# Context values and attended values as three passes of rounded halves; the context's values behind the second query block

## The chip, the cores and the metric

The kernel runs as one program on the 8 cores of one Trainium2 chip, each core with 2 of the 16 batch entries. Nothing is exchanged between cores. The metric is the device time in microseconds (us) of the slowest core. A core has five engines with queues of their own: PE (TensorE, matrix products), DVE (VectorE), ACT (ScalarE), POOL (GpSimd) and SP (SyncE, which issues the loads here). They meet only at semaphores.

## The reference

One decoder layer on `x` (16 x 64 x 512) with a context of 16 x 64 x 512, in fp32:

```
x = layernorm(x + autocorrelation_mix(x))            # FFT correlation, top 6 lags, softmax, shifted sum
q = x Wq.T (16 heads of 96);  k, v = [context; x] Wk.T, Wv.T (4 heads of 96)
p = softmax(q k.T / sqrt(96))                         # 64 queries, 128 keys per batch entry
x = layernorm(x + concat(p v) Wo.T)
x = layernorm(x + ffn(x))                             # gate/up/down with rank-2 additions, hidden 1376
```

Four query heads share one head of keys and values. Such a set is called a head group here, `v` = 0 to 3.

## The kernel before

A core holds ROWS = 128 rows (BC = 2 batch entries of 64). Activations lie transposed, as KD = 4 chunks of 128 features by 128 rows. The order of work on every engine is written out by hand, one instruction stream per engine; there is no scheduler. The first part (to about 24 us) is the autocorrelation and the first layer norm. Then comes attention:

- PE computes the own keys (`project_t(kown, ...)`), the context's values (`context_values`, L264, four fp32 products of 128x384 into bank 7), four turns of the rows (L420), `score(0)`, `queries(1)`, and the own values (`own_values`, L270). Then it goes through the head groups: `turn_probs(v)` (L359) transposes the probabilities PX into bank 3, `score(v)` makes the scores of a group, `queries(v)` projects the queries of the next, `attend(v)` (L367) multiplies the turned probabilities with the values, and `project_out` and `finish_out` multiply with Wo.
- DVE, for each group: `row_max(v)` (L808), `normalise(v)` (L815: reciprocal rc, then the product PX), `probs_out(v)` (L823: the turned probabilities from bank 3 to PT), `heads_hi(v)` (L835: attended values rounded into OTH) and `heads_lo(v)` (L846: what the rounding left, OTL).
- ACT, for each group: the copies of the queries (L598), the rounded WOH (L592) and the four exponentials (L610); the copies of values into VB (L622 for the context, L632 for the own rows) stand among them.
- POOL: what the rounding of each weight left (WVL, X1L, WOL, W13L).

Where both factors are split, a product of fp32 numbers is made in three passes, hi*hi + hi*lo + lo*hi, on the type float32r ("rounded halves"). The own values and the output projection are made so; the context's values and `attend` are plain fp32. In the trace's rows both types are written f32 on PE.

The attention loop on DVE is this list:

```
row_max(0)  normalise(0)  probs_out(0)  row_max(1)  normalise(1)  heads_hi(0)
row_max(2)  probs_out(1)  heads_lo(0)   normalise(2) heads_hi(1)
row_max(3)  probs_out(2)  heads_lo(1)   normalise(3) heads_hi(2)
probs_out(3) heads_lo(2)  heads_hi(3)   heads_lo(3)
```

Of the kernel before, what the change touches and what calls it, by code (L numbers as in the profile page):

```python
# [14 lines left out]
P = 128  # L15
# [63 lines left out]
def decoder_layer(nc, xT, ctxT, wkT, wvT, wqT, woT, w13, w2T, a13, b13, a2, b2, fwd_even, fwd_odd, inv_even, inv_odd, consts, out):  # L79
    ctx = ExitStack()  # L80
    with ctx:
        def sb(name, shape, dt=F32):
            return ctx.enter_context(nc.sbuf_tensor(name, [P] + shape, dt))
# [4 lines left out]
        def sem(name):  # L88
            return ctx.enter_context(nc.semaphore(name))
# [50 lines left out]
        X1N = XT  # L140
        KC, VB = sb("KC", [KV, 2 * BC, S]), sb("VB", [BC, KV * HD])
        QC = sb("QC", [2, BC, G, S])
        nb, sm, rc = sb("nb", [2, 4]), sb("sm", [2, 4]), sb("rc", [2, 4])
        PX, PT, OTH = sb("PX", [2, 4, P]), sb("PT", [2, 4, P]), sb("OTH", [2, CH, ROWS], F32R)
# [4 lines left out]
        queries_mem, probs_mem, turned_mem = (t[:].rearrange(f"p {d} -> p ({d})") for t, d in ((QC, "a b g s"), (PX, "a u r"), (PT, "a u r")))  # L149
        UNUSED = [queries_mem[:, 0:D], queries_mem[:, D:2 * D], X1T[:].rearrange("p k r -> p (k r)"), probs_mem[:, 0:D],  # L150
                  VB[:].rearrange("p b f -> p (b f)"), probs_mem[:, D:2 * D], turned_mem[:, 0:D]]

        bk = [bank(f"bank{i}") for i in range(8)]

        xspec, corr_b, turned, wspec, even_b, odd_b, kproj, kown, vproj = bk[0:2], bk[2:4], [bk[4], bk[3]], [bk[5], bk[0]], bk[2], bk[1], bk[6], bk[5], bk[7]
        var_b, rstd_b, x1r_b = bk[3], bk[3], bk[4]
# [18 lines left out]
            sem("ones_set"), sem("diag_done"), sem("rstd_ps"), sem("x1n_out"), sem("x1r_ps"), sem("x1r_out"))  # L175
        kx_ps, vx_ps, kx_out, vx_out = sem("kx_ps"), sem("vx_ps"), sem("kx_out"), sem("vx_out")
        q_ps, q_out, s_ps, max_ready, exped, p_normed = (
            sem("q_ps"), sem("q_out"), sem("s_ps"), sem("max_ready"), sem("exped"), sem("p_normed"))
        pt_ps, pt_out, pv_ps, ot_hi, ot_lo, wo_ps = sem("pt_ps"), sem("pt_out"), sem("pv_ps"), sem("ot_hi"), sem("ot_lo"), sem("wo_ps")
        wv_hi, wv_lo, x1_hi, x1_lo = sem("wv_hi"), sem("wv_lo"), sem("x1_hi"), sem("x1_lo")  # L180
# [12 lines left out]
        def _(sp):  # L193
# [23 lines left out]
            load("w2", W2[:], w2T)  # L217
            sp.wait_ge(vx_ps, 1)
            load("a2", A2[:], a2.unsqueeze(0).to_broadcast([P, R, 4, FQ]))
# [6 lines left out]
        def _(pe):  # L226
# [36 lines left out]

            def context_values(ks):  # L264
                for k in ks:
                    ins = pe.matmul(vproj[:, 0:KV * HD], CTX[:, k, :], WV[:, k, :], start=k == 0, stop=k == KD - 1)  # L266
                if k == KD - 1:
                    ins.then_inc(vc_ps, 1)

            def own_values(ks):  # L270

                for k in ks:
                    pe.matmul(vproj[:, 0:KV * HD], X1H[:, k, :], WVH[:, k, :], start=k == 0, stop=False)
                    pe.matmul(vproj[:, 0:KV * HD], X1H[:, k, :], WVL[:, k, :], start=False, stop=False)
                    ins = pe.matmul(vproj[:, 0:KV * HD], X1L[:, k, :], WVH[:, k, :], start=False, stop=k == KD - 1)
                if k == KD - 1:
                    ins.then_inc(vx_ps, 1)

# [80 lines left out]
            def turn_probs(v):  # L359
                pe.wait_ge(p_normed, v + 1)  # L360
                if v >= 1:
                    pe.wait_ge(pt_out, v)
                for u in range(4):
                    ins = pe.transpose(pt_b[:, u * P:(u + 1) * P], PX[:, v % 2, u, :], EYE)  # L364
                ins.then_inc(pt_ps, 1)

            def attend(v):  # L367
                pe.wait_ge(pt_out, v + 1)
                pe.wait_ge(kx_out, 2)
                if v == 2:  # L370
                    pe.wait_ge(ot_lo, 1)
                for b in range(BC):
                    ins = pe.matmul(pv_b[v][0:HD, b * 2 * P:(b + 1) * 2 * P], VB[:, b, v * HD:(v + 1) * HD],  # L373
                                    PT[:, v % 2, 2 * b:2 * b + 2, :].rearrange("p a b -> p (a b)"), start=True, stop=True)
                ins.then_inc(pv_ps, 1)
# [40 lines left out]
            project_t(kown, WK, X1N, kx_ps, range(CH), x1n_out)  # L416
            pe.wait_ge(loaded["wv"], 16)
            context_values(range(KD))
            for k in range(KD):
# [15 lines left out]
            turn_probs(1)
# [96 lines left out]
        def _(act):  # L532
# [186 lines left out]
        def _(dve):  # L719
# [282 lines left out]
```

## Time and profile before

| what | value |
|---|---|
| time, median of 3 runs | 83.36 us (83.06 to 90.9) |
| time of the profiled execution | 83.28 us |
| its span on the slowest core (core 4) | 81.5 us; the 8 cores 79.4 to 81.5 |
| PE busy | 72.0 us, 88% |
| DVE busy | 45.1 us, 55% |
| ACT busy | 39.0 us, 48% |
| POOL busy | 32.7 us, 40% |
| mean granted clock of PE on the 8 cores | 0.978 to 0.995 |
| loads | 14.25 MB; the 16 DMA engines are busy until about 48 us |

The span is the time from the first to the last instruction of a core; 1.78 us of the time lie around it. Busy time is the sum of what an engine's instructions cover; matrix products overlap, so a busy PE need not be at its peak. A row of a timeline names an instruction or a run of like ones (x4), its start, its length and, in brackets, how long its engine stood idle before it and what ended that.

### The profile page before, as it was taken

The numbers are of one execution on the slowest core, as the hardware profiler recorded it, in microseconds if no ns is written. First come the engines' busy times: TensorE is split into PE (matmuls) and PEld (weight loads), VectorE is DVE, ScalarE is ACT, GpSimd is POOL, SyncE is SP. The second block draws the span as 40 slices with busy tenths as digits, with TensorE's granted clock in tenths as the row PEclk, the third lists the DMA queues.
The fourth block names the chain that finished last, engine by engine and source line by source line (L and its number), as shares of the span: only waits on it lengthen the run. The fifth ranks groups of instructions, "written<-read, shape, count | busy, mean of one in ns | idle before, by whom it ended". The sixth has DMA issues, their size and how long they took to land.

```text
span 81.5 us, 1330 instructions; the slowest of 8 cores (79.4 to 81.5 us)
## 1 busy us (share of the span) xinstructions
PE 72.0 (88%) x472; PEld 60.3 (74%) x473; DVE 45.1 (55%) x122; ACT 39.0 (48%) x106; POOL 32.7 (40%) x25
## 2 busy tenths in 40 slices
PE   4996999889899999999979999999999999999200
PEld 1285958779889859999959969789976777788000
DVE  1210079563308402226187988999967616999940
ACT  6001337114057296999796799980005236551000
POOL 2000020305179707905915917999900204470020
PEclk9999999999999999999999999999999999999975
DMA  0978999999999999999989870000000000000003
GB/s 21 266 127 276 324 306 336 339 329 353 338 314 355 350 347 335 307 336 338 264 218 243 188 209 32 0 0 8 0 0 0 0 0 0 8 0 0 0 0 129
DMA packets 4002, 14.25 MB, mean 175 GB/s; under 512 B 1052, under 2 KB 1564, under 8 KB 3740
## 3 DMA queue, kind: packets, MB, share of 16 engines
q1 hardware_dynamic: 3852, 14.04, 56.1%
q10 hardware_dynamic: 144, 0.13, 0.5%
q8 instruction: 4, 0.07, 0.3%
q14 instruction: 2, 0.02, 0.1%
HBM read 13.77 MB, written 0.26 MB: 172 GB/s over the span
## 4 chain that ended last, share of the span: by engine, by line
PE 51%; DVE 22%; issue 11%; DMA 6%; ACT 2%; POOL 2%; SPq 1%; POOLq 1%; DVEq 1%
PE bank L252 14%; DMA FT<-in_fwd_odd 6%; PE bank L482 6%; PE bank L355 5%; DVE OTL L852 4%; PE bank L266 3%; DVE PT L827 2%; PE bank L486 2%; DVE OTH L843 2%; DVE OTL L850 2%; POOL PA L714 2%; PE bank L282 2%; PE bank L378 2%; PE bank L236 1%; PE bank L320 1%
## 5 line engine op out<-in xcount | busy, mean ns | idle before, releaser
L702 POOL TENSOR_TENSOR WOL<-WO,WOH 128x1536 fp32r<-128x1536 f32 x4 | 13.8, 3454 | 10.9 <-ACT WOH L596 10.9
L252 PE MATMUL bank<-XT,WQ 128*128 128x128 f32 x72 | 8.5, 275 | 0.0
L252 PEld LDWEIGHTS bank<-XT,WQ 128*128 128x128 f32 x72 | 8.3, 192 | 0.0
L282 PE MATMUL bank<-BUSY 128*128 128x512 bf16 x23 | 6.9, 455 | 1.3 <-DVE BUSY L748 1.2
L683 POOL TENSOR_TENSOR RSTD<-vh,CONSTS 128x1 f32<-128x1 f32 x3 | 1.7, 555 | 12.1 <-DVE vh L741 9.9
L378 PE MATMUL bank<-WOH,OTH 128*128 128x256 f32 x24 | 6.3, 298 | 0.0
L705 POOL TENSOR_TENSOR W13L<-W,WKVR 128x688 fp32r<-128x688 f32 (+1 forms) x2 | 6.3, 3146 | 0.0
L614 ACT ACTIVATE bank<-bank,nb 128x128 f32<-128x128 f32 x16 | 5.4, 337 | 1.8 <-DVE nb L812 1.8
L812 DVE TENSOR_REDUCE nb<-bank 128x4 f32<-128x512 f32 x4 | 2.8, 692 | 5.9 <-PE bank L355 5.9
L596 ACT ACTIVATE WOH<-WO 128x1536 fp32r<-128x1536 f32 x4 | 5.9, 1484 | 0.1
L378 PE MATMUL bank<-WOL,OTH 128*128 128x256 f32 x24 | 5.8, 280 | 0.0
L282 PEld LDWEIGHTS bank<-BUSY 128*128 128x128 bf16 x24 | 2.5, 111 | 4.2 <-issue 1.4
L378 PE MATMUL bank<-WOH,OTL 128*128 128x256 f32 x24 | 5.4, 285 | 0.1
L714 POOL TENSOR_TENSOR PA<-Hb,A 128x344 f32<-128x344 f32 x3 | 3.4, 1136 | 4.8 <-DVE Hb L914 4.8
L355 PE MATMUL bank<-KC,QC 96*128 96x128 f32 x32 | 4.4, 279 | 0.5 <-ACT QC L606 0.4
L355 PEld LDWEIGHTS bank<-KC,QC 96*128 96x128 f32 x32 | 3.9, 191 | 0.9 <-issue 0.9
L378 PEld LDWEIGHTS bank<-WOH,OTH 128*128 128x128 f32 x24 | 4.3, 190 | 0.3 <-issue 0.2
L378 PEld LDWEIGHTS bank<-WOL,OTH 128*128 128x128 f32 x24 | 4.2, 188 | 0.0
L373 PE MATMUL bank<-PT,VB 128*96 128x256 f32 x16 | 4.2, 384 | 0.0
L378 PEld LDWEIGHTS bank<-WOH,OTL 128*128 128x128 f32 x24 | 3.9, 189 | 0.3 <-DVE OTL L852 0.3
L678 POOL MEMSET XS<- 1x128 f32 x1 | 0.2, 195 | 9.7 <-ACT XS L551 9.7
L827 DVE COPY PT<-bank 128x512 f32<-128x512 f32 x4 | 2.7, 687 | 2.1 <-PE bank L364 2.0
(181 smaller groups left out, 171.8 us busy)
## 6 DMA issues: line engine op xcount, KB each, us to landing
WQ<-in_wqT SPq DMA_DIRECT2D x4, 768.0 KB, 13.7
WO<-in_woT SPq DMA_DIRECT2D x4, 768.0 KB, 21.8
W<-in_w SPq DMA_DIRECT2D x1, 1376.0 KB, 12.0
A<-in_a SPq DMA_DIRECT2D x1, 1376.0 KB, 12.3
WKV<-in_wkT SPq DMA_DIRECT2D x1, 768.0 KB, 8.0
WKV<-in_wvT SPq DMA_DIRECT2D x1, 768.0 KB, 9.7
W<-in_w2T SPq DMA_DIRECT2D x1, 768.0 KB, 13.4
B<-in_b SPq DMA_DIRECT2D x1, 512.0 KB, 13.2
```

The lines of the kernel that those rows point to most:

```text
L252: ins = pe.matmul(dst[:, m * P:(m + 1) * P], wts[:, k, m * P:(m + 1) * P], act[:, k, :], start=i == 0, stop=i == KD - 1)
L282: pe.matmul(dst[:], BUSY[:, 0:P], BUSY[:], start=True, stop=True)
L355: ins = pe.matmul(s_b[v % 2][:, u * P:(u + 1) * P], q, KC[0:HD, v, 2 * b:2 * b + 2].rearrange("p a b -> p (a b)"), start=True, stop=True)
L373: ins = pe.matmul(pv_b[v][0:HD, b * 2 * P:(b + 1) * 2 * P], VB[:, b, v * HD:(v + 1) * HD], PT[:, v % 2, 2 * b:2 * b + 2, :].rearrange("p a ...
L378: return pe.matmul(wo_acc[n][:, 0:HALF], heads[:, v % 2, m, :], wts[:, v, m, n * HALF:(n + 1) * HALF], start=start, stop=stop)
L482: pe.matmul(b[:, 0:FQ], rows[:], wts[:, q, w, :], start=i == 0, stop=False)
L596: act.activation(WOH[:, v], WO[:, v], ACT.Copy).then_inc(wo_hi, 1)
L614: ins = act.activation(s_b[v % 2][:, u * P:(u + 1) * P], s_b[v % 2][:, u * P:(u + 1) * P], ACT.Exp, bias=nb[:, v % 2, u:u + 1], accum_out= ...
L702: pool.tensor_tensor(WOL[:, v], WO[:, v], WOH[:, v].bitcast(F32), ALU.subtract).then_inc(wo_lo, 1)
L705: pool.tensor_tensor(W13L[:, q], W13[:, q], W13H[:, q].bitcast(F32), ALU.subtract).then_inc(w13_lo, 1)
L714: pool.tensor_tensor(PA[:, q % 2, :], Hb[:, q, :], A2[:, 1, q, :], ALU.mult).then_inc(low_prods, 1)
L827: dve.tensor_copy(PT[:, v % 2], pt_b[:].rearrange("p (u r) -> p u r", u=4)).then_inc(pt_out, 1)
```

## The change

`values(dst, hi, lo, done)` takes the place of `context_values` and `own_values`: both value products are made in three passes. For the context this needs CTXH (a rounded copy on ACT) and CTXL (a difference on POOL). The context's product moves from behind the own keys to behind the own values, after `queries(1)`; the own values go to bank 6, the context's stay in bank 7. The values are kept as VBH (ACT copies) and VBL (four differences on DVE, `values_lo`, behind `row_max(1)`). The turned probabilities are kept as PTH and PTL: `probs_out` gets a second DVE instruction that waits for the first. `attend` makes six products instead of two. Two POOL memsets clear the pads of VBH and VBL. The load of A2 waits for the context's product in place of the own one.

```diff
-        KC, VB = sb("KC", [KV, 2 * BC, S]), sb("VB", [BC, KV * HD])
+        KC = sb("KC", [KV, 2 * BC, S])
+        VBH, VBL = sb("VBH", [BC, KV * HD + HPC], F32R), sb("VBL", [BC, KV * HD + HPC], F32R)
+        CTXH, CTXL = sb("CTXH", [KD, ROWS], F32R), sb("CTXL", [KD, ROWS], F32R)
...
-            sp.wait_ge(vx_ps, 1)
+            sp.wait_ge(vc_ps, 1)
             load("a2", A2[:], a2.unsqueeze(0).to_broadcast([P, R, 4, FQ]))
...
-            def context_values(ks):
-                for k in ks:
-                    ins = pe.matmul(vproj[:, 0:KV * HD], CTX[:, k, :], WV[:, k, :], start=k == 0, stop=k == KD - 1)
-                if k == KD - 1:
-                    ins.then_inc(vc_ps, 1)
...
+            def values(dst, hi, lo, done):
+
+                for k in range(KD):
+                    pe.matmul(dst[:, 0:KV * HD], hi[:, k, :], WVH[:, k, :], start=k == 0, stop=False)
+                    pe.matmul(dst[:, 0:KV * HD], hi[:, k, :], WVL[:, k, :], start=False, stop=False)
+                    ins = pe.matmul(dst[:, 0:KV * HD], lo[:, k, :], WVH[:, k, :], start=False, stop=k == KD - 1)
+                ins.then_inc(done, 1)
...
             def attend(v):
-                pe.wait_ge(pt_out, v + 1)
-                pe.wait_ge(kx_out, 2)
                 if v == 2:
                     pe.wait_ge(ot_lo, 1)
+                pe.wait_ge(pt_hi, v + 1)
                 for b in range(BC):
-                    ins = pe.matmul(pv_b[v][0:HD, b * 2 * P:(b + 1) * 2 * P], VB[:, b, v * HD:(v + 1) * HD],
-                                    PT[:, v % 2, 2 * b:2 * b + 2, :].rearrange("p a b -> p (a b)"), start=True, stop=True)
+                    for i, (probs, vals) in enumerate(((PTH, VBH), (PTH, VBL), (PTL, VBH))):
+                        if i == 2:
+                            pe.wait_ge(pt_lo, v + 1)
+                        ins = pe.matmul(pv_b[v][:, b * 2 * P:(b + 1) * 2 * P], vals[:, b, v * HD:v * HD + P],
+                                        probs[:, v % 2, 2 * b:2 * b + 2, :].rearrange("p a b -> p (a b)"), start=i == 0, stop=i == 2)
                 ins.then_inc(pv_ps, 1)
...
-            pe.wait_ge(loaded["wv"], 16)
-            context_values(range(KD))
...
-            pe.wait_ge(vc_out, 1)
...
-            own_values(range(KD))
+            values(vown, X1H, X1L, vx_ps)
+            pe.wait_ge(ctx_hi, 1)
+            pe.wait_ge(ctx_lo, 1)
+            values(vproj, CTXH, CTXL, vc_ps)
             turn_probs(0)
             score(1)
             queries(2)
             pe.wait_ge(vx_out, 1)
+            pe.wait_ge(vc_out, 1)
+            pe.wait_ge(v_lo, 2)
             attend(0)
...
             act.activation(X1H[:], X1N[:], ACT.Copy).then_inc(x1_hi, 1)
+            act.activation(CTXH[:], CTX[:], ACT.Copy).then_inc(ctx_hi, 1)
...
-            act.wait_ge(vc_ps, 1)
-            for b in range(BC):
-                ins = act.activation(VB[S * (1 - b):S * (2 - b), b, :], vproj[S * b:S * (b + 1), 0:KV * HD], ACT.Copy)
-            ins.then_inc(vc_out, 1)
             exp_scores(0)
...
-                        ins = act.activation(VB[r, b, :], vproj[r, 0:KV * HD], ACT.Copy)
+                        ins = act.activation(VBH[r, b, 0:KV * HD], vown[r, 0:KV * HD], ACT.Copy)
                     ins.then_inc(vx_out, 1)
+                    act.wait_ge(vc_ps, 1)
+                    for b in range(BC):
+                        ins = act.activation(VBH[S * (1 - b):S * (2 - b), b, 0:KV * HD], vproj[S * b:S * (b + 1), 0:KV * HD], ACT.Copy)
+                    ins.then_inc(vc_out, 1)
...
+            pool.memset(VBH[:, :, KV * HD:].bitcast(F32), 0.0).then_inc(v_cleared, 1)
+            pool.memset(VBL[:, :, KV * HD:].bitcast(F32), 0.0).then_inc(v_cleared, 1)
...
+            pool.wait_ge(ctx_hi, 1)
+            pool.tensor_tensor(CTXL[:], CTX[:], CTXH[:].bitcast(F32), ALU.subtract).then_inc(ctx_lo, 1)
...
-                dve.tensor_copy(PT[:, v % 2], pt_b[:].rearrange("p (u r) -> p u r", u=4)).then_inc(pt_out, 1)
+                pt = pt_b[:].rearrange("p (u r) -> p u r", u=4)
+                dve.tensor_copy(PTH[:, v % 2], pt).then_inc(pt_hi, 1)
+                dve.wait_ge(pt_hi, v + 1)
+                dve.tensor_tensor(PTL[:, v % 2], pt, PTH[:, v % 2].bitcast(F32), ALU.subtract).then_inc(pt_lo, 1)
+
+            def values_lo():
+                dve.wait_ge(vx_out, 1)
+                for b in range(BC):
+                    r = slice(S * b, S * (b + 1))
+                    ins = dve.tensor_tensor(VBL[r, b, 0:KV * HD], vown[r, 0:KV * HD], VBH[r, b, 0:KV * HD].bitcast(F32), ALU.subtract)
+                ins.then_inc(v_lo, 1)
+                dve.wait_ge(vc_out, 1)
+                for b in range(BC):
+                    r = slice(S * (1 - b), S * (2 - b))
+                    ins = dve.tensor_tensor(VBL[r, b, 0:KV * HD], vproj[S * b:S * (b + 1), 0:KV * HD], VBH[r, b, 0:KV * HD].bitcast(F32), ALU.subtract)
+                ins.then_inc(v_lo, 1)
...
             row_max(1)
+            values_lo()
             normalise(1)
```

How DVE's instructions stand, from PX(0) to row_max(2). Before (L820 is the product PX, L827 the copy PT, L812 the row maximum, L841 and L843 the rounded attended values OTH):

```order
L820 TENSOR_TENSOR PX<-bank,rc 128x512
L827 COPY PT<-bank 128x512
L812 TENSOR_REDUCE nb<-bank 128x4
L817 RECIPROCAL rc<-sm 128x4
L820 TENSOR_TENSOR PX<-bank,rc 128x512
L841 CAST OTH<-bank 96x384
L843 CAST OTH<-bank 32x128 x3
L812 TENSOR_REDUCE nb<-bank 128x4
```

In the changed kernel:

```order
L825 TENSOR_TENSOR PX<-bank,rc 128x512
L833 CAST PTH<-bank 128x512
L835 TENSOR_TENSOR PTL<-bank,PTH 128x512
L817 TENSOR_REDUCE nb<-bank 128x4
L841 TENSOR_TENSOR VBL<-bank,VBH 64x384 x2
L846 TENSOR_TENSOR VBL<-bank,VBH 64x384 x2
L822 RECIPROCAL rc<-sm 128x4
L825 TENSOR_TENSOR PX<-bank,rc 128x512
L861 CAST OTH<-bank 96x384
L863 CAST OTH<-bank 32x128 x3
```

Each copy of turned probabilities is followed by a difference, and four differences for the values stand between row_max(1) and the reciprocal of group 1.

The next place is ACT, from the WOH copy of group 0 to the exponentials of group 1. Before:

```order
L596 ACTIVATE WOH<-WO 128x1536
L624 ACTIVATE VB<-bank 64x384 x2
L614 ACTIVATE bank,sm<-bank,nb 128x128 x4
L628 ACTIVATE ROWSB<-bank 128x512
L604 ACTIVATE QC<-bank 96x192 x2
L606 ACTIVATE QC<-bank 32x2x64 x3
L596 ACTIVATE WOH<-WO 128x1536
L636 ACTIVATE VB<-bank 64x384 x2
L614 ACTIVATE bank,sm<-bank,nb 128x128 x4
```

In the changed kernel:

```order
L597 ACTIVATE WOH<-WO 128x1536
L615 ACTIVATE bank,sm<-bank,nb 128x128 x4
L625 ACTIVATE ROWSB<-bank 128x512
L605 ACTIVATE QC<-bank 96x192 x2
L607 ACTIVATE QC<-bank 32x2x64 x3
L597 ACTIVATE WOH<-WO 128x1536
L633 ACTIVATE VBH<-bank 64x384 x2
L637 ACTIVATE VBH<-bank 64x384 x2
L615 ACTIVATE bank,sm<-bank,nb 128x128 x4
```

The context's two value copies have moved from ahead of the first exponentials to ahead of the second.

## Rows read from the trace of the kernel before

**Rows 1.** Busy time by stretch (start:end, length, busy us of each engine, PEclk, DMA share, GB/s).

```profile
43.70:59.25 15.55, 15.31 (x115) 13.52 (x113) 14.49 (x37) 9.82 (x26) 13.15 (x4) 1.00 0.29 75
```

**Rows 2.** The chain of waits in order of time (start us, us, what).

```profile
28.06 2.58 PE bank L266 x8
30.64 0.44 PE bank L420 x4
...
31.97 2.68 PE bank L252 x24
...
36.75 0.44 PE bank L364 x4
...
58.91 0.30 DVE OTL L852
...
59.25 1.33 PE bank L378 x9
```

**Rows 3.** Timeline of DVE (start us, us, instruction, [idle before <- what ended it]).

```profile
38.12 0.69 DVE L812 TENSOR_REDUCE nb<-bank 128x4 f32<-128x512 f32 x1 [0.20 <-PE bank L355]
...
43.70 0.69 DVE L812 TENSOR_REDUCE nb<-bank 128x4 f32<-128x512 f32 x1 [0.59 <-PE bank L355]
44.31 0.68 DVE L827 COPY PT<-bank 128x512 f32<-128x512 f32 x1
44.91 0.54 DVE L850 TENSOR_TENSOR OTL<-bank,OTH 96x384 fp32r<-96x384 f32 x1
45.47 0.89 DVE L852 TENSOR_TENSOR OTL<-bank,OTH 32x128 fp32r<-32x128 f32 x3
...
46.60 0.69 DVE L820 TENSOR_TENSOR PX<-bank,rc 128x512 f32<-128x512 f32 x1
...
49.19 0.69 DVE L812 TENSOR_REDUCE nb<-bank 128x4 f32<-128x512 f32 x1 [0.49 <-PE bank L355]
...
62.31 0.29 DVE L890 CAST XFH<-bank 128x128 fp32r<-128x128 f32 x1 [0.42 <-PE bank L469]
62.63 0.29 DVE L892 TENSOR_TENSOR XFL<-bank,XFH 128x128 fp32r<-128x128 f32 x1
```

**Rows 4.** Timeline of PE around attend(0), score(2), turn_probs(2) and the output passes.

```profile
40.59 1.03 PE L373 MATMUL bank<-PT,VB 128*96 128x256 f32 x4
41.46 0.63 PE L364 MATMUL bank<-CONSTS,PX 128*128 128x128 f32 x4
42.54 1.13 PE L355 MATMUL bank<-KC,QC 96*128 96x128 f32 x8 [0.45 <-ACT QC L606]
...
47.35 0.66 PE L364 MATMUL bank<-CONSTS,PX 128*128 128x128 f32 x4
...
49.34 0.28 PE L378 MATMUL bank<-WOH,OTH 128*128 128x256 f32 x1
49.46 0.28 PE L378 MATMUL bank<-WOL,OTH 128*128 128x256 f32 x1
```

**Rows 5.** Timeline of ACT from the own keys to the queries of group 2.

```profile
28.09 0.49 ACT L565 ACTIVATE KC<-bank 96x384 f32<-96x384 f32 x1 [2.09 <-PE bank L252]
...
29.46 1.48 ACT L596 ACTIVATE WOH<-WO 128x1536 fp32r<-128x1536 f32 x1
...
32.73 0.34 ACT L614 ACTIVATE bank<-bank,nb 128x128 f32<-128x128 f32 x1 [0.78 <-DVE nb L812]
...
37.62 0.98 ACT L636 ACTIVATE VB<-bank 64x384 f32<-64x384 f32 x2
38.84 0.34 ACT L614 ACTIVATE bank<-bank,nb 128x128 f32<-128x128 f32 x1 [0.24 <-DVE nb L812]
...
40.79 0.54 ACT L604 ACTIVATE QC<-bank 96x192 f32<-96x192 f32 x2 [0.35 <-PE bank L252]
```

**Rows 6.** Timeline of POOL, the difference of the own rows.

```profile
26.82 1.27 POOL L698 TENSOR_TENSOR X1L<-XT,X1H 128x512 fp32r<-128x512 f32 x1
```

**Rows 7.** Busy time by stretch, after PE's last product (columns as in rows 1).

```profile
76.00:78.00 2.00, 0.00 (x0) 0.00 (x0) 1.54 (x5) 0.00 (x0) 0.27 (x1) 1.00 0.00 0
```

More of the change, by code:

```diff
@@ L140, in decoder_layer @@
         X1N = XT
-        KC, VB = sb("KC", [KV, 2 * BC, S]), sb("VB", [BC, KV * HD])
+        KC = sb("KC", [KV, 2 * BC, S])
+        VBH, VBL = sb("VBH", [BC, KV * HD + HPC], F32R), sb("VBL", [BC, KV * HD + HPC], F32R)
+        CTXH, CTXL = sb("CTXH", [KD, ROWS], F32R), sb("CTXL", [KD, ROWS], F32R)
         QC = sb("QC", [2, BC, G, S])
         nb, sm, rc = sb("nb", [2, 4]), sb("sm", [2, 4]), sb("rc", [2, 4])
-        PX, PT, OTH = sb("PX", [2, 4, P]), sb("PT", [2, 4, P]), sb("OTH", [2, CH, ROWS], F32R)
+        PX, PTH, PTL, OTH = sb("PX", [2, 4, P]), sb("PTH", [2, 4, P], F32R), sb("PTL", [2, 4, P], F32R), sb("OTH", [2, CH, ROWS], F32R)
         XFH, XFL, TS, BS = sb("XFH", [ROWS], F32R), sb("XFL", [ROWS], F32R), sb("TS", [ROWS], F32R), sb("BS", [4, 2, FQ], F32R)
         t2, ts2 = sb("t2", [R, 4]), sb("ts2", [R])
-        queries_mem, probs_mem, turned_mem = (t[:].rearrange(f"p {d} -> p ({d})") for t, d in ((QC, "a b g s"), (PX, "a u r"), (PT, "a u r")))
+        queries_mem, probs_mem, turned_mem = (t[:].rearrange(f"p {d} -> p ({d})") for t, d in ((QC, "a b g s"), (PX, "a u r"), (PTH, "a u r")))
         UNUSED = [queries_mem[:, 0:D], queries_mem[:, D:2 * D], X1T[:].rearrange("p k r -> p (k r)"), probs_mem[:, 0:D],
-                  VB[:].rearrange("p b f -> p (b f)"), probs_mem[:, D:2 * D], turned_mem[:, 0:D]]
+                  KC[:].rearrange("p v b s -> p (v b s)"), probs_mem[:, D:2 * D], turned_mem[:, 0:D]]
         bk = [bank(f"bank{i}") for i in range(8)]
-        xspec, corr_b, turned, wspec, even_b, odd_b, kproj, kown, vproj = bk[0:2], bk[2:4], [bk[4], bk[3]], [bk[5], bk[0]], bk[2], bk[1], bk[6], bk[5], bk[7]
+        xspec, corr_b, turned, wspec, even_b, odd_b, kproj, kown, vproj, vown = bk[0:2], bk[2:4], [bk[4], bk[3]], [bk[5], bk[0]], bk[2], bk[1], bk[6], bk[5], bk[7], bk[6]
         var_b, rstd_b, x1r_b = bk[3], bk[3], bk[4]
@@ L176, in decoder_layer @@
         kx_ps, vx_ps, kx_out, vx_out = sem("kx_ps"), sem("vx_ps"), sem("kx_out"), sem("vx_out")
+        ctx_hi, ctx_lo, v_lo, v_cleared = sem("ctx_hi"), sem("ctx_lo"), sem("v_lo"), sem("v_cleared")
         q_ps, q_out, s_ps, max_ready, exped, p_normed = (
             sem("q_ps"), sem("q_out"), sem("s_ps"), sem("max_ready"), sem("exped"), sem("p_normed"))
-        pt_ps, pt_out, pv_ps, ot_hi, ot_lo, wo_ps = sem("pt_ps"), sem("pt_out"), sem("pv_ps"), sem("ot_hi"), sem("ot_lo"), sem("wo_ps")
+        pt_ps, pt_hi, pt_lo, pv_ps, ot_hi, ot_lo, wo_ps = sem("pt_ps"), sem("pt_hi"), sem("pt_lo"), sem("pv_ps"), sem("ot_hi"), sem("ot_lo"), sem("wo_ps")
         wv_hi, wv_lo, x1_hi, x1_lo = sem("wv_hi"), sem("wv_lo"), sem("x1_hi"), sem("x1_lo")
@@ L262, in context_keys @@
                     ins.then_inc(kc_ps, 1)
-            def context_values(ks):
-                for k in ks:
-                    ins = pe.matmul(vproj[:, 0:KV * HD], CTX[:, k, :], WV[:, k, :], start=k == 0, stop=k == KD - 1)
-                if k == KD - 1:
-                    ins.then_inc(vc_ps, 1)
[L270 to L277, printed above, removed]
+            def values(dst, hi, lo, done):
[4 more added lines that the diff above has]
+                ins.then_inc(done, 1)
             def keep_busy(dst, n):
@@ L361, in turn_probs @@
                 if v >= 1:
-                    pe.wait_ge(pt_out, v)
+                    pe.wait_ge(pt_lo, v)
                 for u in range(4):
@@ L463, in _ @@
             finish_out(3)
-            pe.wait_ge(pt_out, KV)
+            pe.wait_ge(pt_lo, KV)
             keep_busy(x2_b, 7)
```

## The prediction

> **What bounds the kernel now.** I read the windows first, then the chain of waits, then the timelines of the engines along it.
>
> From 43.70 to 59.25 us (score maxima of head group 2 to the last product with rounded halves) VectorE (DVE) is busy 14.49 of 15.55 us; TensorE (PE) shows 15.31 of 15.55 [rows 1]. Both look full, so the shares decide nothing. The chain decides: PE's last pass for the output starts at 59.25, 0.04 us after VectorE's last OTL instruction (58.91 + 0.30) [rows 2]. The DVE timeline in that stretch has holes only before the row maxima, 0.59 and 0.49 us, both waiting for the scores [rows 3]; and the scores wait for VectorE itself, because `turn_probs(2)` starts at 47.35, 0.75 after PX(2) began at 46.60 [rows 3, 4]. So the stretch is a loop through VectorE: an instruction put between a row maximum and the next PX delays all that follows. After the last row maximum (49.19) VectorE runs without a hole worth naming to 59.21.
>
> Up to score(2) it is different. PE runs one piece behind the other from 28.06, its own order sets the times [rows 2], and score(2) at 42.54 waits 0.45 us for the scalar engine's (ACT's) query copies [rows 4]. There VectorE and ACT have room.
>
> **Removed and moved on PE.** The full fp32 context values, 2.58 us, go [rows 2]. What comes next, the turns for the rows (0.44), runs 28.06 to 28.50; score(0) then needs the first KC copy, which ends at 28.09 + 0.49 = 28.58 [rows 2, 5]. I take 28.62, a wait of 0.12 that was covered before. Score(0) takes 0.89 (31.08 to 31.97), queries(1) 2.68, own values 2.10 (34.65 to 36.75) [rows 2], so they end at 34.29. The twelve new passes for the context have the shape of the own values: 2.10 again, end 36.39. Before: 36.75. **So turn_probs(0) is 0.36 us early**: 2.58 out, 2.10 in, 0.12 for the copy.
>
> Do the new operands arrive? CTXH is one more ACT copy of 512 columns ahead of the KC copy at 28.09, before which ACT stood idle 2.09 us; a WOH copy of 1536 columns takes 1.48 and bounds it from above [rows 5]. CTXL on POOL costs what X1L costs, 1.27, ending near 28.09 + 1.27 = 29.4; its consumer starts at 34.29, and POOL's next subtraction waits for ACT's WOH, 29.46 + 1.48, anyway [rows 5, 6]. Both cost nothing; if CTXL were five microseconds later, PE would wait for it. POOL's two small memsets lie at the very start, before anything is wanted of it. The context's two value copies leave ACT in front of exp(0) and come back behind the own ones: 0.98 for two [rows 5]. Without them exp(0) can start at 30.97, when WOH is rounded, in place of 32.73. From exp(0) to the own value copies ACT needs 4.89 (32.73 to 37.62), so these start at 35.86, the context's at 36.84, and both are out at 37.82 [rows 5]. exp(1) starts at 38.91 (below), so it waits for neither. The load of A2 now waits for the context's products at 36.39, not for the own ones at 36.75: no cost.
>
> **Up to score(2) on VectorE.** The turned probabilities are there at 36.39 + 0.44, and the copy PTH starts 0.03 later, at 36.86. Its new partner PTL reads what PTH wrote. No row has this pair at this size. From above and below: an independent follower starts 0.60 after a 128x512 copy (44.31 to 44.91); a dependent one starts 0.03 after the end of its producer (62.31 + 0.29 to 62.63) [rows 3]. PTL's producer takes 0.69, so **0.72 per head group**, since XFH and XFL are the same pair of instructions at 128 columns. Row_max(1) then starts at 36.86 + 0.72 + 0.61 = 38.19 (before 38.12; 0.61 lies between the starts at 43.70 and 44.31), exp(1) 0.72 later at 38.91 (before 38.84), ending after 1.60 at 40.51 (before from 38.84 to 40.44, since ACT stood idle 0.35 before 40.79); the query copies start at 40.54 in place of 40.79, so score(2) could start at 42.54 - 0.25 = 42.29 [rows 3, 4, 5].
>
> But four subtractions for VBL now stand behind row_max(1). By the nearest row, 384 columns and a jump to another group of partitions, one takes 0.56 (44.91 to 45.47) [rows 3]. They start at 38.80 and end at 38.80 + 3 x 0.56 + 0.54 = 41.02. With the reciprocal between, PX starts 0.24 after the difference before it (45.47 + 0.89 to 46.60), and the turn 0.75 after PX (46.60 to 47.35): turn_probs(1) at 42.01, which takes 0.44 [rows 2 to 4]. Attend(0), six passes at 0.12 (49.34 to 49.46) [rows 4], fits between 41.06 and 42.01. **Score(2) at 42.45: 0.09 us early.** Bounds: if the four overlap as the copy and its follower do (0.46 each) the query copies decide, 0.25 early; if each takes the 0.72 of a dependent pair, 0.55 late.
>
> The Trainium skill ("VectorE: DVE Perf Modes", "Two Vector instructions with no wait between them") holds an instruction whose first partitions lie in another quadrant than the last one's until all before it have finished. By this rule three of the four are held: the sum would keep 0.56; without it 0.46, and 0.15 us less in total. The pair 44.91 to 45.47, from partition 0 to 96, starts after the full 0.54, as the rule has it.
>
> **The loop.** Between row_max(2) and row_max(3) there is one new PTL, in front of PX(2); turn_probs(2) and score(3) follow PX(2), so row_max(3) is 0.72 later, and OTH(1) still fits into the 2.59 from PX(2) to row_max(3), where 0.49 is idle [rows 3]. Between row_max(3) and the last OTL stand two more. Sum on the path: -0.09 + 3 x 0.72 = **+2.07**. The last OTL ends at 61.28, PE's last pass starts at 61.32 and the rest runs as before. PE is not late: attend now takes 0.71 instead of 0.87 (40.59 to 41.46) [rows 4]. Its third pass waits for PTL, but behind PTL(3) VectorE still has OTL(2), 1.45 long (44.91 to 46.36) [rows 3], before OTH(3) wants the product. So 83.28 (the profiled execution, 0.08 under the median and inside the spread of the runs) + 2.07 = 85.35.
>
> **Rivals.**
> - *VectorE decides, as summed*: 85.3, its own range 85.0 to 86.1 from the bounds above and 0.2 for the spread of runs. Chance 0.74.
> - *The dependent subtraction costs no more than an independent one*: 3 x 0.60, and score(2) by the query copies, -0.25: +1.55, 84.8, within 2%. For it speaks only that long pairs may overlap; XFH and XFL speak against. 0.10. The Trainium skill's rule ("VectorE: DVE Perf Modes", "The DRAIN you can't avoid") would give this: a semaphore after each copy cost nothing extra in its measurement. The trace's 0.03 gap after a full producer disagrees with it.
> - *TensorE is the bound and the passes pay* (not slower than before): its gain of 0.36 by turn_probs(0) stays, and four attends give 0.16 each: -1.0, 82.3. It decides if VectorE has over 0.7 us of slack per head group. PE's 15.31 busy speaks for it; the chain and the DVE rows against. 0.06.
> - *Nothing is hidden*: four PTL and four VBL all on the path, 2.88 + 2.24 = 5.1: 88.4. It needs score(2) to wait for VectorE in full; the room before it (0.45 on PE) speaks against, and the 0.36 that PE gains. 0.05.
> - *TensorE's clock falls*: PE would stand idle for 1.0 us before turn_probs(2), from 46.97 (score(2) at 42.45, then 1.13, 2.68 and 0.71) to 47.98. At half clock the turns and scores of two head groups (0.66 and 1.13 each) [rows 4] cost 3.6 more: 88.9. But after the last product the granted clock stays 1.00 through 76 to 78 with PE idle [rows 7]. 0.05.
>
> **The numbers.** The likeliest is 85.3. The range 84.6 to 86.2 takes in the first two cases with their bounds and leaves out the other three (0.16) and a little of the tails. Two per cent is 1.67 us, about what can be told from no change: the line lies at 85.0, only 0.3 under the forecast. Slower by over 2%: 0.74 of the first case less the part that falls short of the line, plus the last two: 0.70. Within: 0.27, which holds the second and third cases and that part. Faster by over 2%: 0.03.
>
> **What would show it.** PTL starting 0.03 after PTH ends (not 0.08 before); score(2) at its old place within 0.2 us; row_max(3) minus row_max(2) 0.72 longer (6.21 after 5.49); the last OTL 2.0 to 2.2 later; the four VBL subtractions 0.56 apart; the granted clock 1.00 from 24 to 60 us. The forecast is wrong if score(2) moves, if a gap opens in VectorE's row between row_max(3) and the last OTL, or if a late attend holds OTH.

## The result and the profile after

The changed kernel takes 86.07 us (median of 4 runs, 85.35 to 86.27) against 83.6 of the kernel before (median of 4; one of them, at 90.9, is a slow run that the ratio leaves out). The ratio is 1.030, with a 95% interval of 1.025 to 1.036: slower by 2.5 us. The profiled execution took 86.17 us, its span is 84.4 us on core 2.

Spans of single cores carry a part that has nothing to do with the change. The chain of the changed kernel begins with a load that took 6.04 us, where the one of before took 5.09:

```profile
1.63 6.04 DMA FT<-in_fwd_odd
```

So I measure inside a core, from the start of the first product of the own keys (26.05 in the changed kernel's rows) to the start of the first product on PE that reads the last OTL (62.40), here called **the interval**. It is 33.93 to 33.95 us before on seven cores and 36.34 to 36.36 after on all eight: **+2.41 us**, which is the whole change of the median within its spread. On core 4 before, whose rows the forecast was worked out on, row_max(2) came 0.10 later than on the other cores and the interval was 34.04, so against that core it is +2.31. Taken apart by row maxima, all counted from the first own-keys product (cores 0 and 3; "the last OTL pass" is the product that ends the interval):

| | before | after | difference | forecast |
|---|---|---|---|---|
| turn_probs(0) | 11.36 | 11.32 | -0.04 | -0.36 |
| row_max(1) | 12.89 | 13.29 | +0.40 | +0.07 |
| row_max(2) | 18.39 | 18.89 | +0.50 | -0.09 |
| row_max(2) to row_max(3) | 5.49 | 5.95 | +0.46 | +0.72 |
| row_max(3) to the last OTL pass | 10.06 | 11.51 | +1.45 | +1.44 |

Busy time of the changed kernel by stretch (start:end, length, busy PE, PEld, DVE, ACT, POOL, PEclk, DMA share, GB/s), up to row_max(2) and from there to the last OTL pass:

```profile
24.00:44.94 20.94, 19.76 (x160) 19.19 (x159) 10.56 (x26) 16.65 (x45) 13.46 (x7) 1.00 1.01 303
44.94:62.40 17.46, 15.14 (x120) 13.88 (x119) 16.51 (x40) 9.83 (x26) 12.80 (x4) 1.00 0.20 66
```

The second row answers to [rows 1]. PE's busy time hardly changed (15.31, now 15.14), while VectorE's grew from 14.49 to 16.51 of a stretch that is 1.9 us longer. The granted clock stayed at 1.00, its upper level.

DVE's timeline in the changed kernel (start us, us, instruction, [idle before <- what ended it]), which answers to [rows 3]:

```profile
38.01 0.69 DVE L833 CAST PTH<-bank 128x512 fp32r<-128x512 f32 x1 [3.75 <-PE bank L360]
38.73 0.69 DVE L835 TENSOR_TENSOR PTL<-bank,PTH 128x512 fp32r<-128x512 f32 x1
39.34 0.68 DVE L817 TENSOR_REDUCE nb<-bank 128x4 f32<-128x512 f32 x1
39.94 1.11 DVE L841 TENSOR_TENSOR VBL<-bank,VBH 64x384 fp32r<-64x384 f32 x2
41.09 1.12 DVE L846 TENSOR_TENSOR VBL<-bank,VBH 64x384 fp32r<-64x384 f32 x2
...
42.33 0.69 DVE L825 TENSOR_TENSOR PX<-bank,rc 128x512 f32<-128x512 f32 x1
43.45 0.56 DVE L861 CAST OTH<-bank 96x384 fp32r<-96x384 f32 x1 [0.43 <-PE bank L371]
44.02 0.89 DVE L863 CAST OTH<-bank 32x128 fp32r<-32x128 f32 x3
44.94 0.69 DVE L817 TENSOR_REDUCE nb<-bank 128x4 f32<-128x512 f32 x1
...
48.56 0.69 DVE L825 TENSOR_TENSOR PX<-bank,rc 128x512 f32<-128x512 f32 x1
...
50.89 0.69 DVE L817 TENSOR_REDUCE nb<-bank 128x4 f32<-128x512 f32 x1 [0.28 <-PE bank L351]
```

PTL starts 0.72 after PTH. The four VBL differences take 2.27 us. Then the new thing: VectorE waits 0.43 us for attend(0), rounds OTH, and goes from there into row_max(2) without a hole. Before, it had waited 0.59 there for the scores.

PE's timeline around the same places, and at the start of the interval:

```profile
26.05 2.84 PE L255 MATMUL bank<-XT,WKV 128*128 128x128 f32 x24
28.73 0.60 PE L416 MATMUL bank<-CONSTS,XT 128*128 128x128 f32 x4
29.52 1.13 PE L351 MATMUL bank<-KC,QC 96*128 96x128 f32 x8 [0.18 <-issue]
30.48 2.84 PE L255 MATMUL bank<-XT,WQ 128*128 128x128 f32 x24
...
37.37 0.60 PE L360 MATMUL bank<-CONSTS,PX 128*128 128x128 f32 x4
...
42.47 0.36 PE L371 MATMUL bank<-PTH,VBH 128*128 128x256 f32 x1 [0.92 <-DVE VBL L846]
...
43.25 0.60 PE L360 MATMUL bank<-CONSTS,PX 128*128 128x128 f32 x4
43.69 1.06 PE L351 MATMUL bank<-KC,QC 96*128 96x128 f32 x8
...
49.30 0.66 PE L360 MATMUL bank<-CONSTS,PX 128*128 128x128 f32 x4 [1.17 <-DVE PX L825]
49.80 1.06 PE L351 MATMUL bank<-KC,QC 96*128 96x128 f32 x8
```

Attend(0) waits for VBL, turn_probs(1) stands behind it in PE's order and starts at 43.25, 0.92 after PX(1) began, where a turn that waits for PX alone starts 0.74 after it (48.56 to 49.30). PE now stands idle 1.17 us before turn_probs(2) (forecast 1.0), waiting for VectorE's PX(2).

What held row_max(2)? Score(2) started at 43.69. The undelayed distance from a score to its row maximum is 1.09 (49.80 to 50.89), which would have put row_max(2) at 44.78; OTH(0), which stands ahead of it in VectorE's list, moved it on by 0.16, to 44.94. So of the 0.50 by which row_max(2) is late, 0.16 is OTH(0)'s place in the list, 0.18 is attend(0) in front of turn_probs(1) (0.92 less 0.74), and the other 0.16 is that PX(1) itself came late.

The end of the chain of waits, which answers to the last rows of [rows 2]: VectorE's last OTL, then PE.

```profile
62.06 0.30 DVE OTL L872
...
62.40 1.32 PE bank L376 x9
```

### The profile page after: what moved, and what is told of

The parts are those of the page before. It is cut to its first block, busy times and chain, and to the rows that moved or that the text cites. A ratio compares the mean times of both kernels' runs of the same rounds, so it can differ in the third digit from the quotient of the medians.

```text
span 84.4 us, 1367 instructions; the slowest of 8 cores (82.4 to 84.4 us)
## 1 busy us (share of the span) xinstructions
PE 70.6 (84%) x485; PEld 60.7 (72%) x485; DVE 49.8 (59%) x130; ACT 39.4 (47%) x107; POOL 34.2 (41%) x28
## 4 chain that ended last, share of the span: by engine, by line
PE 44%; DVE 29%; issue 12%; DMA 7%; POOL 2%; SPq 1%; POOLq 1%; ACT 1%; DVEq 1%
PE bank L255 10%; DMA FT<-in_fwd_odd 7%; PE bank L482 5%; DVE OTL L872 4%; DVE PTH L833 3%; DVE OTH L863 3%; DVE PTL L835 3%; PE bank L351 2%; PE bank L486 2%; DVE OTL L870 2%; POOL PA L719 2%; PE bank L278 2%; PE bank L272 2%; PE bank L271 2%; PE bank L270 2%
## 5 line engine op out<-in xcount | busy, mean ns | idle before, releaser
L833 DVE CAST PTH<-bank 128x512 fp32r<-128x512 f32 x4 | 2.7, 685 | 3.8 <-PE bank L360 3.8
L648 ACT ACTIVATE XN<-ROWSB,m 128x512 f32<-128x512 f32 x1 | 0.7, 721 | 8.0 <-DVE m L904 8.0
L542 ACT ACTIVATE SQ<-bank 128x256 f32<-128x256 f32 x2 | 0.8, 384 | 7.3 <-PE bank L234 3.7
```

What stands on the lines that cost most here:

```text
L833: dve.tensor_copy(PTH[:, v % 2], pt).then_inc(pt_hi, 1)
```

## The experiments

**Theory A**: what VectorE has to do more (PTL per head group, VBL once) is the cost. **Theory B**: TensorE's new order and passes are the cost. Other rivals are named where they are tested. All intervals below are from cores 0, 3, 4 and 5, which agree within 0.07 us, but for e5: there cores 1 to 4 show 39.24 to 39.27 and are given, core 0 shows 39.35, and cores 5 to 7, each with a late row_max(3), 39.52 to 40.31. Times are medians beside the median of before on the same chip.

| kernel | interval | time | before | ratio (95%) |
|---|---|---|---|---|
| changed | 36.35 | 86.07 | 83.6 | 1.030 (1.025 to 1.036) |
| e1 values only | 33.90 | 82.96 | 83.03 | 0.997 (0.994 to 1.000) |
| e2 attend only | 36.39 | 85.64 | 83.03 | 1.029 (1.024 to 1.034) |
| e3 no PTL | 33.90 | 82.92 | 83.03 | 1.001 (0.997 to 1.004) |
| e4 no VBL | 35.81 | 84.89 | 83.03 | 1.020 (1.014 to 1.027) |
| e5 PTL twice | 39.25 | 89.2 (one run) | 83.29 | |
| e6 PTH on ACT | 35.15 | 84.04 | 83.29 | 1.010 (1.005 to 1.016) |
| e7 before, PT on ACT | 33.30 | 82.28 | 83.29 | 0.988 (0.984 to 0.992) |
| e8 own VBL early | 35.80 | 85.55 | 83.29 | 1.025 (1.020 to 1.031) |
| e9 e1 with PT on ACT | 33.25 | 82.36 | 83.09 | 0.994 (0.991 to 0.997) |
| e10 three passes, rearranged | 34.22 | 83.45 | 83.09 | 1.002 (0.997 to 1.006) |
| e11 gap filled | 36.35 | 85.51 (one run) | 83.09 | |

With 2% as the mark, the changed kernel and e2 are slower than before, e4 and e8 can't be told from the mark, and the other kernels with a ratio lie within it; there the ratio only says on which side of 1 they stand, and the interval carries the argument.

### The two halves of the change

**e1, the values' part alone.**

```diff
-                dve.wait_ge(pt_hi, v + 1)
-                dve.tensor_tensor(PTL[:, v % 2], pt, PTH[:, v % 2].bitcast(F32), ALU.subtract).then_inc(pt_lo, 1)
...
-                    for i, (probs, vals) in enumerate(((PTH, VBH), (PTH, VBL), (PTL, VBH))):
...
+                    ins = pe.matmul(pv_b[v][0:HD, b * 2 * P:(b + 1) * 2 * P], VB[:, b, v * HD:(v + 1) * HD],
+                                    PTH[:, v % 2, 2 * b:2 * b + 2, :].rearrange("p a b -> p (a b)"), start=True, stop=True)
...
-            values_lo()
```

> Only the values' part of the change: the context's product in three passes behind queries(1), attend in two fp32 products with VB and one copy PT as before. The interval from the first own-keys product to the last OTL pass on PE is 33.94 us before and 36.35 in the changed kernel on nearly every core. Theory A (VectorE's added instructions are the cost): 33.6 to 34.0, time within 0.5 us of before. Theory B (TensorE's new order and passes are the cost, as score(0) now starts behind a gap): 34.8 or more, time at least 0.8 us over before.

Interval 33.90, 0.04 under before. DVE's row maxima 1 and 2 show the same distance as before (5.50) and the hole before the second one is back:

```profile
37.77 0.69 DVE L811 TENSOR_REDUCE nb<-bank 128x4 f32<-128x512 f32 x1 [0.20 <-PE bank L351]
...
43.27 0.69 DVE L811 TENSOR_REDUCE nb<-bank 128x4 f32<-128x512 f32 x1 [0.49 <-PE bank L351]
```

The values' part costs nothing and gives 0.04: theory B falls for the value products and PE's new order. (The six products of attend are not in e1; e3 has them.)

**e2, the attend part alone.**

```diff
             project_t(kown, WK, X1N, kx_ps, range(CH), x1n_out)
+            pe.wait_ge(loaded["wv"], 16)
+            context_values(range(KD))
...
-            pe.wait_ge(ctx_hi, 1)
-            pe.wait_ge(ctx_lo, 1)
-            values(vproj, CTXH, CTXL, vc_ps)
```

> Only the attend part: context values in fp32 at their old place behind the own keys and their copies ahead of exp(0), all else as changed (PTH, PTL, VBH, VBL, six products). Theory A: the whole cost stays, interval 36.2 to 36.8, time 2.2 to 2.9 us over before. Theory B: at most 1.2 us over before.

Interval 36.39, +2.45: all of the cost, and 0.04 more than the whole change, which is what e1 gave. The two halves add up.

### VectorE's added instructions, one kind at a time

**e3, PTL left out** (the third pass takes PTH a second time, so the kernel leaves lo*hi out of its result):

```diff
-                dve.wait_ge(pt_hi, v + 1)
-                dve.tensor_tensor(PTL[:, v % 2], pt, PTH[:, v % 2].bitcast(F32), ALU.subtract).then_inc(pt_lo, 1)
...
-                    for i, (probs, vals) in enumerate(((PTH, VBH), (PTH, VBL), (PTL, VBH))):
-                        if i == 2:
-                            pe.wait_ge(pt_lo, v + 1)
+                    for i, (probs, vals) in enumerate(((PTH, VBH), (PTH, VBL), (PTH, VBH))):
```

> The changed kernel without the difference PTL: the third pass of attend uses PTH again, so lo*hi is left out of the result; PE does the same six products. Theory A: the loop is as long as before, row_max(2) to row_max(3) 5.3 to 5.5 and row_max(3) to the last OTL pass 10.06; with the VBL differences still in front of PX(1) the interval is 33.9 to 34.3. Theory B: 35.5 or more, since PE's work is unchanged.

Interval 33.90. PE does all that it does in the changed kernel, six products per attend and three passes per value, and the whole cost is gone. row_max(3) to the last pass is back at 10.06. So theory B falls for attend's passes too.

**e4, VBL left out** (the middle pass takes VBH a second time, so the kernel leaves hi*lo out of its result):

```diff
-            pe.wait_ge(v_lo, 2)
...
             row_max(1)
-            values_lo()
```

> The changed kernel without the four differences VBL: the middle pass uses VBH again, so hi*lo is left out of the result. Theory A: only the 0.50 us by which row_max(2) came late goes; the loop behind it keeps its two PTL after row_max(3) (11.51) and one before (5.95 to 6.2): interval 35.8 to 36.1. Rival C (VBL's 2.2 us all on the path): 34.1.

Interval 35.81. DVE's timeline:

```profile
38.04 0.68 DVE L816 TENSOR_REDUCE nb<-bank 128x4 f32<-128x512 f32 x1
...
40.50 0.69 DVE L824 TENSOR_TENSOR PX<-bank,rc 128x512 f32<-128x512 f32 x1
...
43.09 0.69 DVE L816 TENSOR_REDUCE nb<-bank 128x4 f32<-128x512 f32 x1 [0.54 <-PE bank L351]
```

row_max(1) is as late as in the changed kernel (13.29), yet row_max(2) comes at 18.35, 0.54 earlier: 2.27 us of VBL cost 0.54, because the rest lies beside the exponentials and the query copies. Rival C as it stands here (all of it on the path) falls. And e3 with e4 shows that neither delays row_max(2) much alone: with VBL but no PTL it comes at 18.45 (18.55 on cores 1, 5 and 7), 0.10 to 0.20 behind e4's. It takes PTL(0), which delays row_max(1), and VBL behind it.

**e5, PTL made twice:**

```diff
+                dve.tensor_tensor(PTL[:, v % 2], pt, PTH[:, v % 2].bitcast(F32), ALU.subtract).then_inc(pt_once, 1)
+                dve.wait_ge(pt_once, v + 1)
                 dve.tensor_tensor(PTL[:, v % 2], pt, PTH[:, v % 2].bitcast(F32), ALU.subtract).then_inc(pt_lo, 1)
```

> The changed kernel with PTL made twice, the second waiting for the first: the result is the same. Theory A: a dependent pair costs 0.72 wherever it stands on the path, so row_max(2) to row_max(3) grows from 5.95 by 0.72 to 6.67, row_max(3) to the last OTL pass from 11.51 by 1.44 to 12.95, and row_max(1) comes 0.72 later; interval 36.35 + 2.9 = 39.2. Rival D (there is still room in a wait of the loop, as there was before the change, where 0.26 of 0.72 vanished): row_max(2) to row_max(3) grows by less than 0.5.

Cores 3 and 4 show 39.25: row_max(2) to row_max(3) 6.68, row_max(3) to the last pass 12.96, row_max(1) 0.73 later (14.02). On cores 0 to 4 each dependent difference added to the changed kernel costs 0.72 to 0.73 in every part, so rival D falls: the room that hid 0.26 of the first one is used up. On cores 5, 6 and 7 row_max(2) to row_max(3) took 7.75, 6.95 and 7.13; why is open.

### Where the room was

**e7, the kernel before with its copy PT on ACT** (W13H(0) moved behind the last exponentials):

```diff
+            def probs_hi(v):
+                act.wait_ge(pt_ps, v + 1)
+                if v >= 2:
+                    act.wait_ge(pv_ps, v - 1)
+                act.activation(PT[:, v % 2], pt_b[:].rearrange("p (u r) -> p u r", u=4), ACT.Copy).then_inc(pt_out, 1)
...
+                probs_hi(v - 1)
                 exp_scores(v)
...
+            probs_hi(KV - 1)
```

> The kernel before with its copy PT made by ACT at the same place. Theory A (VectorE's instructions set the loop, 0.60 each): row_max(3) to the last OTL pass falls by 1.0 to 1.2 until PE's own work or the exponentials take over, row_max(2) to row_max(3) by 0.1 to 0.3: interval 32.6 to 33.1, time 0.8 to 1.3 under before. Rival E (PE is full, 15.31 of 15.55 us, so VectorE's relief gives nothing): 33.8 or more.

Interval 33.30, 0.2 over the expected range; time 1.2% under before (0.8 to 1.6%). Two parts missed. Row_max(3) to the last pass fell to 9.41, by 0.65 and not by 1.0 to 1.2, because VectorE now waits there for others: 0.21 for the exponentials, which ACT makes behind the copy, and 0.39 for attend(3) (core 4):

```profile
51.32 0.18 DVE L823 RECIPROCAL rc<-sm 128x4 f32<-128x4 f32 x1 [0.21 <-ACT bank L620]
...
55.47 0.56 DVE L841 CAST OTH<-bank 96x384 fp32r<-96x384 f32 x1 [0.39 <-PE bank L373]
```

And row_max(2) to row_max(3) stayed at 5.49, with 0.60 us less on VectorE. PE and DVE in that stretch:

```profile
46.04 0.69 DVE L826 TENSOR_TENSOR PX<-bank,rc 128x512 f32<-128x512 f32 x1
...
46.90 0.60 PE L364 MATMUL bank<-CONSTS,PX 128*128 128x128 f32 x4
...
47.89 1.13 PE L355 MATMUL bank<-KC,QC 96*128 96x128 f32 x8 [0.39 <-ACT QC L606]
```

PX(2) is ready early, the turn is done by 47.5, and score(3) waits for ACT's query copies. So between row_max(2) and row_max(3) **two chains run side by side**: VectorE's, and queries(3), ACT's copies, score(3). The weight loads of PE in the kernel before show the same (PEld is PE's weight load):

```profile
47.99 0.97 PEld L355 LDWEIGHTS bank<-KC,QC 96*128 96x128 f32 x8 [0.23 <-issue]
```

There the load for score(3) stood idle 0.23 us though the turn ran; in the changed kernel it starts at 49.69 with no idle time before it. The second chain was the longer one before, by the 0.26 that PTL did not cost there (0.72 less 0.46). It starts at score(2) and not at row_max(2): where OTH(0) holds row_max(2) back, in e3 and e6, row_max(2) to row_max(3) is 5.34 to 5.38, less than the 5.49 of before, while score(2) to score(3) is 5.42 to 5.46 (5.49 before).

**e6, the changed kernel with PTH on ACT:**

```diff
-                dve.tensor_copy(PTH[:, v % 2], pt).then_inc(pt_hi, 1)
...
+                act.activation(PTH[:, v % 2], pt_b[:].rearrange("p (u r) -> p u r", u=4), ACT.Copy).then_inc(pt_hi, 1)
```

> The changed kernel with the copy PTH made by ACT (behind its WOH copy, ahead of the exponentials; W13H(0) moved behind the last exponentials), PTL stays on VectorE. VectorE then has one instruction per group for the turned probabilities, as before the change. Theory A: the loop falls back: row_max(3) to the last OTL pass 10.0 to 10.3, row_max(2) still up to 0.5 late; interval 34.2 to 34.9, time 0.3 to 1.0 over before. If ACT's place is bad (the exponentials wait for the turned probabilities), row_max(2) to row_max(3) stays at 5.95 or more.

Interval 35.15, 0.25 over the expected range. Row_max(2) to row_max(3) fell to 5.34, so the exponentials do not hold that stretch. But the copy of group 0 stands behind the four value copies on ACT, so row_max(1) comes at 13.81 and row_max(2) at 19.41, each 0.52 later than in the changed kernel. And PTL now waits for ACT, whose exponentials must come after the copy. ACT and DVE (the copy, then row_max(3) and PTL(2)):

```profile
48.98 0.60 ACT L615 ACTIVATE PTH<-bank 128x512 fp32r<-128x512 f32 x1
...
48.86 0.69 DVE L823 TENSOR_REDUCE nb<-bank 128x4 f32<-128x512 f32 x1 [0.39 <-PE bank L351]
49.68 0.69 DVE L839 TENSOR_TENSOR PTL<-bank,PTH 128x512 fp32r<-128x512 f32 x1
```

PTL starts 0.82 after the row maximum instead of 0.61; such waits make row_max(3) to the last pass 10.39 and not 10.06 (expected 10.0 to 10.3).

**e8, the own VBL in VectorE's hole** (3.75 us, before PTH(0)):

```diff
-            probs_out(0)
-            row_max(1)
-            values_lo()
+            own_lo()
+            probs_out(0)
+            row_max(1)
+            context_lo()
```

(ACT's copies of the own values also move ahead of its WOH copy of group 1.)

> The changed kernel with ACT's copies of the own values ahead of its WOH copy of group 1, and the two own differences VBL in VectorE's hole ahead of probs_out(0). Only two differences are left behind row_max(1). Theory A (VBL, attend(0), OTH(0), row_max(2) is a chain and costs 0.50): row_max(2) 0.4 to 0.5 earlier, held then by score(2); interval 35.8 to 36.0. If the hole is too small, row_max(1) comes later than 13.29 and the gain is under 0.2.

Interval 35.80, row_max(2) at 18.34, 0.54 earlier: two of the four differences out of the way give as much as leaving out all four (e4). The two that are left no longer hold the reciprocal, which waits for ACT's exponentials:

```profile
39.89 1.12 DVE L850 TENSOR_TENSOR VBL<-bank,VBH 64x384 fp32r<-64x384 f32 x2
41.44 0.18 DVE L824 RECIPROCAL rc<-sm 128x4 f32<-128x4 f32 x1 [0.43 <-ACT bank L615]
```

### Together

**e9** is e1 with e7's move of the copy.

> The values' part of the change (e1) together with the copy PT on ACT (e7), attend in fp32. Theory A (the two don't meet: the first is worth 0.04 at row_max(2), the second 0.64 behind row_max(3)): interval 33.2 to 33.3, time within 0.3 of e7, that is 1.2 to 1.6% under before. Rival F (ACT, which now makes the turned copy of group 0 behind four value copies, holds the exponentials of group 1): row_max(1) to row_max(2) over 5.7, interval 33.5 or more.

Interval 33.25: 0.05 under e7, as the parts say, and ACT holds nothing up (row_max(1) to row_max(2) 5.49). The time, 82.36, lies 0.6% under before (0.3 to 0.9%), where 1.2 to 1.6% was expected, so the sum of the parts shows in the interval but not in the time. Both e7 and e9 are under the kernel before by less than 2%, and under the changed one by more.

**e10** is e8 with PTH of groups 1 to 3 on ACT, and of group 0 on VectorE:

```diff
+                if v == 0:
+                    dve.tensor_copy(PTH[:, 0], pt).then_inc(pt_hi, 1)
...
+                if v > 1:
+                    probs_hi(v - 1)
                 exp_scores(v)
```

> The changed kernel with the own differences in VectorE's hole (e8), PTH of group 0 left on VectorE and PTH of groups 1 to 3 on ACT. Theory A: row_max(1) 13.29 and row_max(2) 18.35 after the first own-keys product as in e8, row_max(2) to row_max(3) 5.4 to 5.5 (held by the query copies, as before the change), row_max(3) to the last OTL pass 10.39 as in e6: interval 34.1 to 34.3, time 0.1 to 0.5 over before. Rival C (three passes cost TensorE something of their own): 34.8 or more.

Interval 34.22, its parts 13.29, 18.34, 5.49 and 10.39 all as expected; time 1.002 of before. That is every three-pass product of the changed kernel with its result unchanged, 0.28 us over before, so rival C as it stands here (the passes cost TensorE something of their own) falls. Against e9, where attend stays in fp32, it is 0.97 more, and all of that lies behind row_max(3) (10.39 against 9.41), where VectorE makes PTL.

**e11, a product of zeros in PE's gap before score(0):**

```diff
             ins.then_inc(x1r_ps, 1)
+            keep_busy(q_b[1], 1)
             score(0)
```

> The changed kernel with one product of 128x512 zeros (bf16) between the turns of the rows and score(0), where PE otherwise waits for the first KC copy. In the changed kernel score(0) starts 0.79 after the turns and 0.96 ahead of queries(1); before the change 0.43 and 0.90, with no wait. If the lost lead of 0.3 is mostly the pipeline that runs empty in the gap, score(0) to queries(1) falls to 0.90 and turn_probs(0) comes up to 0.2 earlier than 11.32. If it is the copy alone, turn_probs(0) stays at 11.27 or more.

Nothing moved: turn_probs(0) at 11.32. PE on core 3:

```profile
26.12 0.60 PE L416 MATMUL bank<-CONSTS,XT 128*128 128x128 f32 x4
...
26.56 0.38 PE L278 MATMUL bank<-BUSY 128*128 128x512 bf16 x1
26.87 0.97 PEld L351 LDWEIGHTS bank<-KC,QC 96*128 96x128 f32 x8 [0.33 <-issue]
26.91 1.13 PE L351 MATMUL bank<-KC,QC 96*128 96x128 f32 x8
```

Score(0) still starts 0.79 after the turns, and its product starts 0.04 after its own weight load, which waits. So the wait for the KC copy costs, and filling PE beside it is no help.

## Why the prediction came out as it did

Forecast 85.35; the median came out at 86.07, inside the range and 0.7 over the forecast. About 0.3 of that is the starting point (83.28 for a median of 83.6). Inside a core the sum was +2.07 against +2.41. The bound was read rightly (VectorE decides, TensorE's passes don't pay): e3 and e1 show it. Three terms were off. Two were too low, by 0.32 (the lead of turn_probs(0)) and 0.27 (the rest of row_max(2)), and one was 0.26 too high (the first PTL of the loop), so it is in part luck that the sum came so close. By the signs that the prediction set itself it failed in two: score(2) moved by 0.42 (17.22 to 17.64 after the first own-keys product on cores 0 and 5; 0.31 against core 4) and not within 0.2, and a late attend(0) held OTH(0). Row_max(2) to row_max(3) is 5.95, not 6.21.

The first point below needs one more row of PE's timeline before the change, the context's values:

```profile
27.89 2.75 PE L266 MATMUL bank<-WKV,CTX 128*128 128x384 f32 x8
```

- **"turn_probs(0) is 0.36 us early"** missed: 0.04. The step that failed is the start of score(0). The turns run from 28.73 and score(0) starts at 29.52, 0.79 later and not 0.56, and then keeps PE for 0.96 (29.52 to 30.48), not 0.89. Part of it is a reading error: the chain gives each piece the time from the end of the one before, so the row "28.06" of [rows 2] stood 0.17 behind the instruction's own start (27.89, the row above), and a lead computed from it up to a gap is 0.17 too large. Of the rest, 0.06 is the hand-over (0.10 from the copy's end at 29.42 to score(0), where 0.04 was taken) and 0.07 is the longer stay of score(0).
- **"Score(2) at 42.45"** and row_max(2) with it missed: +0.50 for -0.09. 0.32 is the lost lead. The rest is "attend(0) fits between 41.06 and 42.01": it did not. It began 0.26 after the last VBL's end (42.21 to 42.47), not 0.04, and occupied PE for 0.78 to the turn's start, 0.18 later than PX(1) alone asked for. I then followed PX to the turn, but not attend(0) to OTH(0), which stands in front of row_max(2) in VectorE's own list and adds 0.16. The chain that ended last was VBL, attend(0), OTH(0), row_max(2), with the one over the turn and score(2) only those 0.16 shorter; e4 prices VBL on both at 0.54. One term went the other way: PX(1) started 0.12 after VBL's end, not 0.24.
- **0.72 for each pair** was right as the price of the pair: PTL starts 0.72 after PTH, and e5 shows it again in each of its parts. On the path the first one cost 0.46. "So the stretch is a loop through VectorE" was true only to 0.26: e7 shows the query copies as the other chain, the longer one before the change. The last two cost 1.45 together, forecast 1.44.
- **The four VBL at 0.56** held: 39.94 + 2.27 = 42.21. The two rows of each pair (1.11 and 1.12 for two) leave no overlap. This agrees with the rule of the Trainium skill ("VectorE: DVE Perf Modes", "Two Vector instructions with no wait between them") by which a change of quadrant holds the next instruction.
- The rival by which a dependent difference costs no more than an independent one is out: 38.01 + 0.69 to 38.73 is a start 0.03 after the end, while the independent row maximum behind it (39.34) started 0.08 before PTL's end. The section "The DRAIN you can't avoid" of the same page of the Trainium skill reports that a semaphore after each of eight copies cost nothing extra; for this pair, where the second waits for the first and reads its result, the measured start is 0.72 after the first and not 0.60.
- The clock rival is out: 1.00 in both stretches, in spite of 1.17 us of idle time on PE.
- The three costs put at nothing (CTXH, CTXL, the A2 load) were nothing: e1 contains them all and is not slower than before.

## What to carry to other kernels

Splitting a product into rounded passes adds work on the engine that makes the remainders, here VectorE; price it there first. Where one engine's list alternates between stages, follow each new wait to the next entry of that list, not only along the data: here part of the late attend(0) was paid by a row maximum that needs none of its values. And before adding to a busy engine, look for an engine with a hole for what it does already: here one copy moved to ACT took 0.64 us off the interval (e7), the value passes 0.04 (e1).

## What was not expected of the hardware

- A wait on PE can cost more than its release, by what stands behind it in PE's queue. Attend(0)'s first product started 0.26 us after the end of the VectorE instruction that released it, on all eight cores, where turn_probs(2) started 0.05 after PX(2) and the pass with the last OTL 0.04 after OTL. In the kernel's order the wait for VBL stands in front of attend's own wait for PTH, and the trace has both as instructions of PE's load queue (PEldq), 51 ns each, the first at 42.3, the second at 42.4, with the first load behind them at 42.44 (rows below; L433 is the wait for VBL, L366 the one for PTH). No run puts the wait that ends last behind the others, so what that would give back is open.
- Four turned blocks (128x512) cost ACT 0.60 us and VectorE 0.69, so the move in e7 was no dearer for the engine that took it.

```profile
L433 PEldq EVENT_SEMAPHORE  x1: 51/51/51, 42.3 to 42.3; - x1
L366 PEldq EVENT_SEMAPHORE  x2: 51/51/51, 42.4 to 52.2; - x2
...
42.44 0.19 PEld L371 LDWEIGHTS bank<-PTH,VBH 128*128 128x128 f32 x1 [1.08 <-issue]
```
